# Sixty-six matmuls with an unread result, put into the head of a graph layer

**Profile.** One profiled execution on the slowest core, in us unless ns is written; L12 is line 12 of the kernel. 1 busy time (PEld: TensorE's weight loads), 2 busy tenths in 40 slices (PEclk: granted clock), 3 DMA queues, 4 the chain that ended last, 5 costly groups with the idle time before them and its releaser, 6 DMA issues.

```text
span 608.7 us, 19214 instructions
## 1 busy us (share of the span) xinstructions
PE 546.4 (90%) x4552; PEld 522.7 (86%) x4600; DVE 525.0 (86%) x2406; ACT 534.5 (88%) x2504; POOL 379.1 (62%) x396
## 2 busy tenths in 40 slices
PE   1455999999999999999999999999999999999761
PEld 0445899899999999989999999999999999999661
DVE  6751389898999999989999999999999999999986
ACT  0223799999999999999999999999999999999883
POOL 2777777777777777777767677676776767200000
PEclk9986899999999999999999999999999999999996
DMA  4323678788888788787877878778787787756642
GB/s 101 97 71 107 168 186 222 205 209 217 213 212 226 196 224 217 209 222 194 226 217 205 228 192 220 211 210 225 187 228 213 205 226 193 204 157 169 166 118 69
DMA packets 193111, 115.12 MB, mean 189 GB/s; under 512 B 15085, under 2 KB 186550, under 8 KB 193078
## 3 DMA queue, kind: packets, MB, share of 16 engines
q1 hardware_dynamic: 178480, 87.95, 51.9%
q0 software_dynamic: 12544, 25.72, 18.6%
q10 hardware_dynamic: 2054, 1.08, 0.8%
HBM read 75.72 MB, written 38.97 MB: 188 GB/s over the span
## 4 chain that ended last, share of the span: by engine, by line
ACT 46%; PE 31%; issue 12%; DVE 5%; DMA 2%; SPq 2%; ACTq 1%; DVEq 0%
ACT squares L565 12%; ACT un L598 11%; ACT squares L539 6%; PE ps_u L779 5%; PE ps_u L781 5%; PE ps_z L761 3%; ACT xT L560 3%; PE ps_z L746 3%; ACT xdT L534 3%; PE ps_z L748 3%; PE ps_t L796 2%; ACT hT L611 2%; ACT emT L554 2%; PE ps_h L803 2%; PE ps_x L769 2%
## 5 line engine op out<-in xcount | busy, mean ns | idle before, releaser
L473 POOL DMA_INDIRECT pair_rows<-in_x,gather_idx x392 | 378.9, 967 | 143.2 <-issue 112.6
L779 PE MATMUL ps_u<-u_x_gate,xT 128*128 128x129 f32 x784 | 155.3, 280 | 11.0 <-ACT un L598 9.0
L781 PE MATMUL ps_u<-window,onehot 128*128 128x128 f32 x784 | 151.2, 274 | 0.0
L779 PEld LDWEIGHTS ps_u<-u_x_gate,xT 128*128 128x128 f32 x784 | 118.5, 191 | 14.8 <-issue 7.4
L781 PEld LDWEIGHTS ps_u<-window,onehot 128*128 128x128 f32 x784 | 119.0, 192 | 0.0
L598 ACT ACTIVATE un<-ps_u,u_rstd 128x128 f32<-128x128 f32 x392 | 112.4, 374 | 3.2
L1117 DVE TENSOR_SCALAR out_rows<-y,y_small,y_rstd 128x128 f32<-128x128 f32 x392 | 110.2, 357 | 4.5 <-ACT y_rstd L621 4.5
L565 ACT ACTIVATE squares<-ps_u 128x128 f32<-128x128 f32 x392 | 108.1, 302 | 4.9 <-PE ps_u L781 4.7
L1065 DVE SCALAR_TENSOR_TENSOR y<-ps_h,gate_small,x_rows 128x128 f32<-128x128 f32 x392 | 109.8, 342 | 1.1 <-PE ps_h L803 1.1
L565 ACT ACTIVATION_READ_ACCUMULATOR squares<-ps_u 128x1 f32 x392 | 90.4, 233 | 0.0
L1072 DVE BATCH_NORM_STATS2 y_stats<-y 128x6 f32<-128x128 f32 x392 | 84.7, 279 | 0.0
(11 more groups left out here) (132 smaller groups left out, 989.8 us busy)
## 6 DMA issues: line engine op xcount, KB each, us to landing
x_rows<-in_x SPq DMA_DIRECT2D x98, 256.0 KB
out<-out_rows SPq DMA_DIRECT2D x98, 256.0 KB
window<-rows_scratch SPq DMA_DIRECT2D x196, 112.9 KB
rows_scratch<-msg_rows SPq DMA_DIRECT2D x49, 258.0 KB
pair_rows<-in_x,gather_idx POOLq DMA_INDIRECT x392
const_in<-in_constants ACTq DMA_DIRECT2D x1, 570.0 KB, 7.2
rows_scratch<-pad_rows SPq DMA_DIRECT2D x5, 64.5 KB, 3.7
const_in<-in_constants SPq DMA_DIRECT2D x1, 320.0 KB, 3.8
```

The source lines that it names most:

```text
L473: return nc.gpsimd.indirect_dma_start(rows[:, j * P:(j + 1) * P], None, x, bass.IndirectOffsetOnAxis(ap=offsets, axis=0))
L779: nc.tensor.matmul(u_tile(j, ROW), tile(xT[b], j), u_x_gate[:], start=True, stop=False, skip_group_check=True)
L781: last = nc.tensor.matmul(u_tile(j, P), tile(onehot[b], j), window[slot][:, j * ROW:j * ROW + P], start=False, stop=True, skip_group_check ...
```

**Timings so far.**

- runs: 606.64, 607.79, 609.39 us, median 607.79
- the profiled execution: 610.86 us, span from first to last instruction 608.7 us
- busy over the span: PE 546.4 us, ScalarE 534.5, VectorE 525.0, GpSimd 379.1
- mean granted TensorE clock: 0.977

**Computes.**

```python
em = jnp.concatenate([x[src], x[dst]], axis=-1)
em = jax.nn.relu(layer_norm(em @ msg_w + msg_b, msg_g, msg_beta))
em = em * edge_weights[:, None]
msgs = jax.ops.segment_sum(em, dst, num_segments=num_nodes)
counts = jax.ops.segment_sum(jnp.ones((src.shape[0], 1), x.dtype), dst, num_segments=num_nodes)
messages = msgs / (counts + 1e-08) * (counts > 0)
gate = jax.nn.sigmoid(x @ gate_w + gate_b)
h_new = jax.nn.relu(layer_norm(jnp.concatenate([x, messages], axis=-1) @ upd_w + upd_b, upd_g, upd_beta))
y = gate * h_new + (1.0 - gate) * x
out = layernorm(x + y)
```

**Modification.** Three calls of a new function `keep_busy` are added to TensorE's program. Each multiplies the tile of ones by itself, 128 by 128 by 384 columns in bfloat16, into columns 512 to 895 of `ps_u`, which nothing reads afterwards. Forty such products stand between the table transposes and the wait for `sel_ready`, behind a new wait for `idx_ready` 2 (columns 512 to 707 hold the target index until VectorE has copied it out); six stand behind the transposes of `mean_weights`, and twenty ahead of the wait for `odd_ready`. Nothing else changes.

```diff
                 table_transposes(i, table, ps)
 
+            def keep_busy(n):
+
+                for _ in range(n):
+                    nc.tensor.matmul(ps_u[:, 512:512 + 3 * P], ones_bf[:],
+                                     ones_bf[:].unsqueeze(1).to_broadcast([P, 3, P]), start=True, stop=True)
+
+            pe.wait_ge(idx_ready, 2)
+            keep_busy(40)
             pe.wait_ge(sel_ready, 1)
             for n in range(2 * T):
                 for c in range(2):
@@ -711,8 +719,10 @@
 
             def mean_weights():
                 table_transposes(3, mean_weight, ps_u[:, 256:512])
+                keep_busy(6)
 
             def general_and_starts():
+                keep_busy(20)
                 pe.wait_ge(odd_ready, 1)
```

**Outcome.** The edit saved 0.72% of the run time.

Six runs of the changed kernel took 601.74 to 606.31 us, median 602.73, against 607.75 for the kernel before. The ratio is 0.9928, with a 95% interval of 0.9899 to 0.9957: 5.0 us less by the medians, where 3.7 had been forecast. The profiled execution took 602.66 us, with a span of 600.5.

What follows compares the result with a forecast made beforehand. The head was taken as one serial chain with PE partly at the lower clock; 1.2 + 4.0 = 5.2 us, less 1.5 the median run lacked, gave 3.7 below 607.79: 604.1 us, range 600.6 to 608.2.

Steps and rivals of the forecast that it cites:

- the signs named for being wrong: Clock of 0.50 somewhere in 42 to 55 us, odd_sum waiting for PE, or the walk's earlier start lost again.
- The lower clock ahead of 27.80: The sel products ran at the lower clock until about 27.80 us, 5.65 us after their start, despite the clock column.
- The first term: Forty products ahead of sel speed up the sel products: 1.2 us taken, between ends of 0 and 2.8.
- The six: In the 2.21 us gap ahead of the zn transposes: 1.0 us at full clock, 1.9 at the lower, free.
- The twenty: Ahead of odd_sum: 3.3 us from 38.53 to 41.8, fitting with 0.8 us to spare.
- The rival called slower: Added products run at the lower clock and hold back sel or odd_sum: 0.7 to 3.0 us lost, chance 0.05.
- The second term: From 42.68 us, message, zn transposes, update and rows run at full clock as in group 0: 4.0 us gained.
- the bound below: The clock falls at the first gap behind message of group 1: only 2.0 us of 4.0 left, or less.
- its rival in which the clock falls anyway: Clock lost ahead of sel and again before zn of group 1: about 0.5 us gained, 607.3, chance 0.30.
- The 1.5 us taken off: Half of the profiled run's 3.07 us above the median, taken as slow clock the median run didn't have.
- Reaching the end: Gathers leave 4.0 us for landing, so the head's gain lasts; otherwise under 1 us is cut off.

Runs made afterwards that it cites:

- the repeat: The changed kernel once more with no edit, against the kernel before: 605.71 us, ratio 0.9967.
- forty_five: The changed kernel with 45 products in place of 20 ahead of the wait for odd_sum: 609.33 us, ratio 1.0008.
- moved: The changed kernel with 54 products ahead of sel, more in later gaps, 13 ahead of PE's branch, first x_rows load ahead of a store: 603.02 us, ratio 0.9925.
- all_gaps: The changed kernel with more products in the later gaps (15, 5, 6, 10) and the earlier ones (4, 12 in place of 6, 5): 609.55 us, ratio 1.0007.
- no_branch: The changed kernel with 15, 5, 6 and 10 more products in the later gaps and PE's branch on is_general out: 605.95 us, ratio 0.9966.
- ahead_of_branch: The changed kernel with 13 more products behind message of group 1, ahead of PE's branch on is_general: 605.83 us, ratio 0.9968.

**Why the prediction was right, and where not.**

The sign held: 604.1 forecast, 602.73 measured, and 605.71 in the repeat, both within the range of 600.6 to 608.2. The forecast gain of 3.7 us lies between the two sets, 5.0 and 1.9. How it came out near is in part luck, for two of the signs named for being wrong appeared: a clock of 0.50 between 42 and 55 us, and `odd_sum` waiting for PE.

*The lower clock ahead of 27.80* was right: added products brought `sel` from 6.38 us to 3.68. Two readings were off without bearing on the sum: the slices of the earlier trace rows with a lower clock are the third to the fifth and the last one, and the 0.22 us put down to "issue" in the earlier trace rows stand where the bias product of group 1 belongs, whose record is missing.

*The first term* had two outcomes, 2.8 where the clock is kept over the gap and 1.2 where it isn't, and 1.2 was taken. Both occur. Of the eight profiles with forty full products ahead of `sel`, four show 3.7 us (the gain is 2.7) and four 5.3 (1.1). The clock was kept over gaps of 1.38, 2.31, 2.77 and 3.16 us ahead of `sel` and lost in gaps of 3.05, 3.25, 3.29 and 3.52, so the gap was the weak point that it was called. The choice between the two outcomes was too definite: the mean of the eight is 1.9, and 1.6 against the mean of the four profiles that have no such products (6.38, 5.10, 6.31, 6.55).

*The six* were free: they end ahead of the `zn` transposes, with 1.24 us to spare.

*The twenty* were put at 3.3 us with 0.8 to spare. In the first profile they took 3.9, because the clock was at 0.50 from 33.12 to 36.53, and the product of `odd_sum` (ready at 38.46) started 0.66 us late; in the second they took 3.3 and it didn't wait. The rival called slower had the right mechanism, and `forty_five` shows its price: 3.1 us late, some 2.5 us of time.

*The second term, 4.0 us,* is where the working failed. Its first piece came as forecast (`message` of group 1, 1.66 us). The reason given for the rest was that the gaps behind it are those that group 0 ran through at full clock. They are not: the gap of 2.43 us in the earlier trace rows hid PE's branch, which group 0 doesn't have. With `message` faster, `zn` is ready before the branch is through, and PE idles for 2.74 us (3.22 in the second profile), 0.37 and 0.84 of it with `zn` waiting. The clock then falls at 46.7 in both, update and rows take 2.92 and 3.79 us in place of the forecast 2.03, and `message` of group 2, at full clock before, now loses 1.57 (3.52 − 1.95). From `odd_sum` ready to the walk it is 22.0 and 23.0 us, against 22.8 in the first profile of before and 21.5 in the second. So of 4.0 us next to nothing arrives in these profiles: less than the 2.0 of the bound below, by the "or less" that the prediction added to it. For the second half of the change its rival in which the clock falls anyway came true.

*The 1.5 us taken off* for what the median run didn't have had a sound reason: the second profile of before has `sel` in 5.10 us and shorter slow stretches. Its size can't be tested. From `sel` to the walk, before took 43.25 and 40.65 us in two profiles, the change 39.79 and 42.38. The first pair alone gives 3.5 us, the means 0.9.

*Reaching the end* held: the lead of 4.9 us at group 2's `zn` is not lost. It grows in the walk, to 8.1 us at the `zn` of group 30 (359.44 us in place of 367.50), which the change doesn't explain. No wait for `pair_rows` appeared.

So the sum came close to the first measured time by luck: an overestimate in the second term and 3.3 us of the first result that the head doesn't explain make up for each other. What the traces show is that the added products raise the clock and that the pieces under it run faster; that this, and not the difference between sets, made the time less is shown for `moved` (0.9925, with its load moved as well) better than for the change. How much the change is worth stays open between the two sets, 1.9 and 5.0 us; the sets of one kernel differ by 1.5.

**What to carry to other kernels.**

Work that only keeps an engine's clock up has to cover every gap until the next dense stretch; in this kernel, covering the first ones moved the slow stretch to the next gap that was left, and most of the gain went with it. A filler is only free up to the next thing that stands behind it in its engine's queue, so it belongs ahead of a wait for data and not behind one, and never where a branch has already used up the gap. And before a few microseconds are put down to an edit, the kernel should be measured against itself, and two profiles of each laid side by side.

**What the runs showed of the hardware.**

A branch on a value that is read from memory took PE 2.7 to 3.2 us from the end of its last product to its next instruction (2.73 in `all_gaps`, 3.22 in the repeat), and none where it was taken out (`no_branch`); 13 products queued ahead of it left 1.6 to 1.8 us (`ahead_of_branch`, `moved`). It appears in no row of its own, only as idle time put down to "issue" or to the engine that PE would next have waited for.

The Trainium skill ("TensorE: Matmul & The Clock Gate", Part 1: The HAM clock gate) says that the number of slow matmuls differs between runs of one kernel. The traces agree: in two profiles of the kernel before, the 32 `sel` products took 6.38 and 5.10 us, and later the clock fell once between 33 and 56 us in one (41.45, for 13.65 us) and three times in the other (33.9, 40.8, 47.6, each for 3.4).
